# A graph network on one core: part of an edge gather issued row by row by SyncE, and a batch norm applied to transposed sums

**Profile.** One profiled execution on the slowest core, in us unless ns is written; L12 is line 12 of the kernel. 1 busy time (PEld: TensorE's weight loads), 2 busy tenths in 40 slices (PEclk: granted clock), 3 DMA queues, 4 the chain that ended last, 5 costly groups with the idle time before them and its releaser, 6 DMA issues.

```text
span 4315.7 us, 29960 instructions
## 1 busy us (share of the span) xinstructions
PE 3183.3 (74%) x9336; PEld 1799.3 (42%) x9336; DVE 1348.1 (31%) x2735; ACT 494.5 (11%) x1296; POOL 3212.4 (74%) x3352
## 2 busy tenths in 40 slices
PE   2777776777777777777788777777777777777768
PEld 2444443344443443434554343444444344344436
DVE  8842344222222222222452222222222222222227
ACT  5300000000000000000380000000000000000007
POOL 3777777777777777777777777777777777777776
PEclk7777777887878778788877778777777877877779
DMA  9233333333333333333343333333333333333337
GB/s 298 86 109 105 104 98 99 105 105 105 105 105 104 105 104 105 105 105 105 88 131 105 105 106 105 105 106 105 105 106 105 105 106 106 105 106 106 105 104 222
DMA packets 228740, 484.55 MB, mean 112 GB/s; under 512 B 63037, under 2 KB 126905, under 8 KB 228579
## 3 DMA queue, kind: packets, MB, share of 16 engines
q0 software_dynamic: 159744, 413.44, 33.6%
q1 hardware_dynamic: 68268, 69.13, 5.1%
q10 hardware_dynamic: 567, 0.00, 0.0%
HBM read 466.84 MB, written 38.49 MB: 117 GB/s over the span
## 4 chain that ended last, share of the span: by engine, by line
POOL 71%; issue 23%; DVE 3%; DMA 1%; ACT 1%; PE 1%; SPq 0%; POOLq 0%; DVEq 0%; ACTq 0%
POOL rows L435 71%; DMA rows<-in_x 1%; ACT acc L647 1%; DVE bn_stats L859 1%; PE mm_ps L606 1%; DVE work L1091 0%; DVE acc L1097 0%; DMA acc<-in_x 0%; DVE bn_mv L871 0%; DVE ln_stats L741 0%; PE agg_ps L509 0%; PE mm_ps L541 0%; DVE ln_half L728 0%; DMA rows<-node_rows,edge_ints 0%; DVE ln_bias L761 0%
## 5 line engine op out<-in xcount | busy, mean ns | idle before, releaser
L435 POOL DMA_INDIRECT rows<-node_rows,edge_ints x3328 | 3192.6, 959 | 1031.8 <-issue 1011.2
L509 PE MATMUL agg_ps<-rows,onehot 128*128 128x257 f32 (+1 forms) x6304 | 2652.8, 525 | 999.9 <-DMA rows<-node_rows,edge_ints 971.2
L509 PEld LDWEIGHTS agg_ps<-rows,onehot 128*128 128x128 f32 x6304 | 1231.2, 237 | 2268.4 <-DMA rows<-node_rows,edge_ints 2137.8
L1016 DVE SCALAR_TENSOR_TENSOR acc<-agg_ps,in_first,acc 128x257 f32 (+1 forms) x394 | 191.1, 485 | 2892.0 <-PE agg_ps L509 2888.0
L904 DVE TENSOR_TENSOR onehot<-dst_all,lane_ps 128x1024 f32<-128x1024 f32 x394 | 477.0, 1211 | 1.5 <-issue 1.5
L696 ACT ACTIVATE acc<-mm_ps,vec 128x128 f32<-128x128 f32 x392 | 122.4, 363 | 2099.9 <-PE mm_ps L541 2099.9
L541 PEld LDWEIGHTS mm_ps<-work,w_a 128*128 128x128 f32 x1568 | 334.5, 296 | 33.4 <-ACT work L690 5.1
L541 PE MATMUL mm_ps<-work,w_a 128*128 128x128 f32 x1568 | 326.9, 379 | 3.1 <-ACT work L690 2.9
L690 ACT COPY work<-tr_ps 128x256 f32<-128x256 f32 x196 | 72.9, 372 | 1597.0 <-PE tr_ps L532 1597.0
L606 PE MATMUL mm_ps<-w_b,work 128*128 128x256 f32 x784 | 176.9, 388 | 28.6 <-ACT work L709 18.9
L1016 DVE SCALAR_TENSOR_TENSOR acc<-agg_ps,in_second,acc 128x257 f32 (+1 forms) x394 | 187.7, 476 | 0.0
(11 more groups left out here) (152 smaller groups left out, 500.5 us busy)
## 6 DMA issues: line engine op xcount, KB each, us to landing
rows<-node_rows,edge_ints POOLq DMA_INDIRECT x3328, 2.7
node_rows<-acc SPq DMA_DIRECT2D x28, 896.0 KB, 7.1
acc<-in_x SPq DMA_DIRECT2D x13, 896.0 KB, 12.1
rows<-in_x SPq DMA_DIRECT2D x13, 896.0 KB, 7.4
out<-acc SPq DMA_DIRECT2D x13, 896.0 KB
acc<-in_x SPq DMA_DIRECT2D x1, 768.0 KB
rows<-in_x SPq DMA_DIRECT2D x1, 768.0 KB
out<-acc SPq DMA_DIRECT2D x1, 768.0 KB
```

The source lines that it names most:

```text
L435: pool.indirect_dma_start(tile_of(slot, j, D), None, tables[layer][:, :], bass.IndirectOffsetOnAxis(src_all[:, g * G + j:g * G + j + 1], 0 ...
L509: mm = pe.matmul(agg_ps[g % 2][:, 0:width], onehot[:, g % 2, t, :], tile_of(g % R, t, width), start=(t == 0), stop=(t == G - 1))
L1016: dve.scalar_tensor_tensor(to, agg_ps[g % 2][:, 0:width], lanes[:, g:g + 1], to, ALU.mult, ALU.add).then_inc(sums_added, 1)
```

**Old kernel.**

| what | value |
|---|---|
| median of 3 runs | 4318.41 us (4317.06 to 4318.73) |
| the profiled execution: its own time | 4317.57 us |
| the profiled execution: its span in the profile | 4315.7 us |
| mean granted TensorE clock | 0.792 |
| busy: PE, POOL, DVE, ACT | 3183.3, 3212.4, 1348.1, 494.5 us |
| mean DMA rate | 112 GB/s |

**Task.**

```python
h = jnp.maximum(_layernorm(x, axis=-1), 0.0)
# _L0_gnn_ref(h):
h = _batchnorm(h, g0, b0)                      # BN0
for W1, b1, gamma, beta, W2, b2 in layers:     # two layers
    agg = jax.ops.segment_sum(h[src], dst, num_segments=n)
    z = h + agg
    z = jax.nn.relu(_batchnorm(z @ W1 + b1, gamma, beta))
    h = jax.nn.relu(z @ W2 + b2)
x = x + jax.nn.relu(h)
```

**Modification.** In 23 groups of each layer (8, 16, 32, 40, ... 192) the last tile is no longer gathered by GpSimd. SyncE loads the 128 node numbers of that tile into registers, 32 at a time, and issues one plain DMA of 1 KB for each row, into two buffers of their own. The node numbers are copied to a place where they stand 128 in a row. BN0 is no longer applied by VectorE: ScalarE scales the transposed sum by feature while it copies it out of PSUM, and the shift enters the first product as a row of shift times weights, multiplied with a row of edge counts that TensorE transposes from the extra column. The loop of the general path, which this data does not take, is unrolled differently.

```diff
+SP_EVERY = 8
+SP_GROUPS = [g for g in range(SP_EVERY, NGR, SP_EVERY) if not PLAIN <= g < 32]
+SP_BUFS = 2
+SP_AT = 32
...
+            def fetch_rows(layer, g):
+                n = SP_GROUPS.index(g)
+                if n >= SP_BUFS:
+                    sp.wait_ge(groups_done, layer * NG + SP_GROUPS[n - SP_BUFS] + 1)
+                elif n == 0:
+                    sp.wait_ge(table_stored, 16 * NCH * (layer + 1))
...
+                for at_lane in range(0, P, SP_AT):
+                    _, found = nc.values_load_multi_w_load_instructions(
+                        sp_src[g % P:g % P + 1, g // P, at_lane:at_lane + SP_AT], engines=(mybir.EngineType.SP,),
+                        min_val=0, max_val=N - 1, skip_runtime_bounds_check_because="every source is a node")
+                    for i, node in enumerate(found):
+                        lane = at_lane + i
+                        sp.dma_start(sp_rows[lane:lane + 1, n % SP_BUFS, 0:D], tables[layer][bass.ds(node, 1), :]
+                                     ).then_inc(row_landed[layer][n % SP_BUFS], 16)
+
+            for g in SP_GROUPS[0:SP_BUFS]:
+                fetch_rows(0, g)
...
+            for g in SP_GROUPS[SP_BUFS:]:
+                fetch_rows(0, g)
...
+            for g in SP_GROUPS:
+                fetch_rows(1, g)
...
-                    for j in range(G):
+                    for j in range(TILES[g]):
...
+            def shift_product():
+
+                pe.wait_ge(bn_step, BN)
+                for k in range(KC):
+                    mm = pe.matmul(set_ps[0:1, 0:D], bn_shift[:, k:k + 1], w_a[0][:, k, :], start=(k == 0), stop=(k == KC - 1))
                 mm.then_inc(setup_products, 1)
...
-                        of = node_major[:, par, k * P:(k + 1) * P] if layer == 0 else half_block(b, k)
-                        mm = pe.transpose(tr_ps[par][:, k * P:(k + 1) * P], of, ident[:, :])
+                        mm = pe.transpose(tr_ps[par][:, k * P:(k + 1) * P], half_block(b, k), ident[:, :])
+                    if layer == 0:
+                        mm = pe.matmul(tr_ps[par][0:1, D:D + P], acc[:, b * DP + D:b * DP + D + 1], ident[:, :],
+                                       start=True, stop=True)
...
+                        if layer == 0:
+                            mm = pe.matmul(to, shift_row[0:1, o * P:(o + 1) * P], degree_row[0:1, par, :], start=False,
+                                           stop=last, skip_group_check=True)
...
+                    if layer == 0:
+
+                        act.copy(degree_row[0:1, b % 2, :], tr_ps[b % 2][0:1, D:D + P])
+                        for k in range(KC):
+                            ins = act.activation(feat_major[:, b % 2, k, :], tr_ps[b % 2][:, k * P:(k + 1) * P], ACT.Identity,
+                                                 scale=bn_scale[:, k:k + 1])
...
-                def hand_over(b, par):
-
-                    dve.wait_ge(sum_transposed, b + 1)
-                    dve.tensor_tensor(scaled[:, par, :], block_of(b), affine_rows[:, 0, :], ALU.mult).then_inc(sum_scaled, 1)
-                    dve.wait_ge(sum_scaled, b + 1)
-                    dve.scalar_tensor_tensor(node_major[:, par, :], affine_rows[:, 1, :], acc[:, bass.ds(b * DP + D, 1)],
-                                             scaled[:, par, :], ALU.mult, ALU.add).then_inc(sum_ready, 1)
```

More of the change, by code:

```diff
@@ L69 @@
 SLOT_BEFORE = [max([h for h in range(g) if SLOT[h] == SLOT[g]], default=None) for g in range(NG)]
-QUADS = NGR // R
+SP_EVERY = 8
+SP_GROUPS = [g for g in range(SP_EVERY, NGR, SP_EVERY) if not PLAIN <= g < 32]
+SP_BUFS = 2
+SP_AT = 32
+PERIOD = SP_EVERY * SP_BUFS
+ALIKE = 32
+PERIODS = (NGR - ALIKE) // PERIOD
+FILLED = [G] * (NG - 1) + [(TAIL + P - 1) // P]
+TILES = [G - 1 if g in SP_GROUPS else FILLED[g] for g in range(NG)]
 PREP_GROUPS = [(max(PLAIN, c * P), min(NGR, (c + 1) * P)) for c in range(NC_G)]
@@ L123, in build @@
         edge_tmp = work[:, NC_G * GE:2 * NC_G * GE].rearrange("p (c e) -> p c e", e=GE)
-        node_major = work[:, 0:2 * D].rearrange("p (u f) -> p u f", f=D)
-        scaled = work[:, 2 * D:4 * D].rearrange("p (u f) -> p u f", f=D)
         feat_major = work[:, 4 * D:(4 + CH) * D].rearrange("p (u k f) -> p u k f", k=KC, f=P)
@@ L130, in build @@
         work_ints = work[:, :].bitcast(I32)
+        sp_rows = work[:, 0:SP_BUFS * DP].rearrange("p (u w) -> p u w", w=DP)
+        sp_src = edge_ints[:, NG * G:NG * G + NC_G * P].rearrange("p (c e) -> p c e", e=P)
         win_dst = work_ints[:, WIN_DST:WIN_DST + WIN + 1]
@@ L187, in build @@
         diag = sb("diag", [P, 2, KC, P])
-        affine_rows = sb("affine_rows", [P, 2, D])
+        shift_row = sb("shift_row", [1, D])
+        degree_row = sb("degree_row", [1, 2, P])
         agg_ps = [pb(f"agg_ps{i}", [P, 512]) for i in range(2)]
@@ L216, in build @@
         src_ready = sem("src_ready")
+        row_landed = [[sem(f"row_landed{i}_{j}") for j in range(SP_BUFS)] for i in range(2)]
+        row_ones = sem("row_ones")
         rest_marked = sem("rest_marked")
@@ L234, in build @@
         pair_measured = sem("pair_measured")
-        sum_scaled = sem("sum_scaled")
-        sum_ready = sem("sum_ready")
         sum_transposed = sem("sum_transposed")
@@ L290, in build @@
         POOL_SETUP = 7
+        POOL_ROWS = POOL_SETUP + 1
         SETUP_CHECKED = 19
@@ L294, in build, with landed, last_landed, sp_count @@
         PREP_ROUNDS = 5
-        def landed(layer, g):
-            before = layer * SLOT.count(SLOT[g]) + SLOT[0:g].count(SLOT[g])
-            return (before + 1) * 16
+        def landed(layer, g, t):
+            fetched = [h for h in range(NG) if SLOT[h] == SLOT[g] and t < TILES[h]]
+            return (layer * len(fetched) + sum(h <= g for h in fetched)) * 16
+        def last_landed(layer, slot, t):
+            return landed(layer, max(h for h in range(NG) if SLOT[h] == slot), t)
+        def sp_count(g):
+            return 16 * P * (SP_GROUPS.index(g) // SP_BUFS + 1)
         def edge_rows(of, at, step, n, width):
@@ L341, in _ @@
                 sp.dma_start(to[PLAIN:P, 0:width], edge_rows(of, LOW, STRIDE, REST, width)).then_inc(windows_loaded, 16)
+            def fetch_rows(layer, g):
[5 more added lines that the diff above has]
+                    if layer == 0:
+                        sp.wait_ge(pool_setup, POOL_ROWS)
+                        sp.wait_ge(row_ones, 1)
+                if layer == 1 and n < SP_BUFS:
+                    last = max(h for h in SP_GROUPS if SP_GROUPS.index(h) % SP_BUFS == n)
+                    sp.wait_ge(groups_done, last + 1)
+                if layer == 0 and g >= PLAIN:
+                    sp.wait_ge(src_plain, 1 if g < P else 2)
+                for at_lane in range(0, P, SP_AT):
[8 more added lines that the diff above has]
+                fetch_rows(0, g)
             sp.wait_ge(windows_free, 1)
@@ L409, in _ @@
             assert done == POOL_SETUP
+            setup(pool.tensor_copy(sp_src, src_rows[:, :, (G - 1) * P:G * P]))
+            assert done == POOL_ROWS
             pool.wait_ge(setup_done, SETUP_FOLDED - 2)
@@ L427, in gather @@
                         pool.wait_ge(groups_done, layer * NG + before + 1)
-                    for j in range(G):
+                    for j in range(TILES[g]):
                         if before is not None and before >= NGR:
-                            pool.wait_ge(tile_landed[slot][j], landed(layer, before))
+                            pool.wait_ge(tile_landed[slot][j], landed(layer, before, j))
                         elif before is None and layer and slot >= R - 2:
-                            pool.wait_ge(tile_landed[slot][j], landed(0, max(h for h in range(NG) if SLOT[h] == slot)))
+                            pool.wait_ge(tile_landed[slot][j], last_landed(0, slot, j))
                         limits = dict(bounds_check=NPAD - 1, oob_is_err=False) if g >= NGR else {}
@@ L443, in _ @@
                 for j in range(G):
-                    pool.wait_ge(tile_landed[slot][j], landed(1, max(h for h in range(NG) if SLOT[h] == slot)))
+                    pool.wait_ge(tile_landed[slot][j], last_landed(1, slot, j))
         @block.tensor
@@ L502, in walk, with sum_tiles @@
                 width = D + 1 if layer == 0 else D
+                def sum_tiles(to, lanes_of, g, later=None):
+                    for t in range(FILLED[g]):
+                        if t < TILES[g]:
+                            at_tile = tile_of(SLOT[g], t, width)
+                            count = landed(layer, g, t)
+                            if later is None:
+                                pe.wait_ge(tile_landed[SLOT[g]][t], count)
+                            else:
+                                pe.wait_ge(tile_landed[SLOT[g]][t],
+                                           later * (landed(layer, g + PERIOD, t) - count) + count)
+                        else:
+                            buf = SP_GROUPS.index(g) % SP_BUFS
```

(73 more changed lines are left out.)

**Effect.** Run time went down by 1.5%.

The kernel takes 4253.4 us (median of 4 runs, 4248.7 to 4254.7) against 4318.6 us before; the ratio is 0.9849, 95% interval 0.9835 to 0.9862. That is 65.2 us less; 4256 us had been forecast.

The account below looks back on a forecast made before the run. The prediction took the walks to be bound by GpSimd issuing gathers. From 4318.4 us it took 57.4 us for gathers and 5 us for BN0's move, giving 4256 us, range 4238 to 4278 us.

Parts of the forecast that it names:

- 46 gathers: Both walks: one gather fewer in 23 groups of each layer, all on GpSimd's chain, 46 x 1.247 = 57.4 us.
- SyncE keeps up: Both walks: SyncE issues a row in 0.35 to 0.5 us, within the 0.61 us that GpSimd's gathers allow.
- The way to the other side: Both walks: a row costs SyncE over 0.61 us; at 0.75, about 800 us more, some 5050 us; slower: chance 0.15.
- BN0's move, 5 us forecast: Layer 0's walk: without VectorE's two operations per block, some 1,570 gathers give back up to 9 us; 5 us taken.
- both with idle time: Layer 0: ScalarE and TensorE, which get small operations from BN0's move, have idle time for them; no size given.

**Why the prediction was right.**

**The main cause.** The kernel became 65.2 us faster (4253.4 against 4318.6 us), and most of it is the gathers that SyncE took over. GpSimd issues one indirect DMA every 1.25 us in both walks and waits for nobody, so each gather taken from it shortens the walk by that much. The prediction put 46 gathers at 57.4 us. With SyncE's rows alone, VectorE applying BN0 as before, and the 3 gathers at a layer's end that feed no sum left out as in the whole change, the kernel took 4257.8 us against 4316.4 us on the same chip, 58.7 us less (ratio 0.9867, interval 0.9851 to 0.9884). Layer 1's walk, in which nothing but the rows changed, shortened from 1969.5 to 1941.1 us between its first gather and its last summed one, 28.4 us for 23 gathers. This step held.

**SyncE keeps up.** The prediction gave a row 0.35 to 0.5 us, against 0.61 us at which SyncE would set the pace, starting from 0.28 us of the nearest one-row load; what it added for the register load and the address had no row behind it. A row measured 0.48 us: 0.225 us for the DMA's issue, 0.066 us for its address, 0.07 us for the register load, the rest for gaps. That is near the top of the estimate; SyncE still had 711 us of waiting left over both walks. The way to the other side was real, only not here: with a tile in every fourth group SyncE was 68% of the chain and the kernel took 6202.7 us.

**BN0's move, 5 us forecast.** The prediction reckoned that VectorE's two operations per block slow layer 0's gathers, that up to 9 us come back without them, and took 5 us. This mechanism was right: layer 0's gathers lost 11.2 us of extra time, and their rate came up to layer 1's (401 in 500 us, after 399). What the prediction left out is the end of layer 0: "both with idle time" holds for ScalarE and TensorE during the walk, but not once the gathers are over and the last three blocks run one link after another. That stretch grew from 12.5 to 22.0 us, so that two terms of about 10 us nearly cancel. With BN0's move alone the kernel took 4314.7 us against 4316.4, 1.7 us less (ratio 0.9996, interval 0.9986 to 1.0006). On top of SyncE's rows it was worth 6.5 us by the medians (65.2 less 58.7, each against the kernel before measured beside it), with intervals that overlap. So the runs show that this term is small; whether it is nearer to 0 or to the 5 us of the sum they leave open.

**What filled the gap.** The change also leaves out, in each layer, 3 gathers of the last group that feed no sum. The prediction didn't see them. By the traces GpSimd was no longer the last to finish in two stretches: the change of layers became 1.6 us shorter, since GpSimd was by then further ahead than the dense part between the walks (batch norm, second product, store of the table), and at the end GpSimd's closing drain of 9.3 us no longer came last, 2.5 us. Without leaving out the 3 gathers it would still have come last at the end, by an estimate from the 1.30 us that each of the others there took. These terms were read from the traces and not tried by themselves. With the 28.75 us of each walk, the 11.2 and 0.9 us of layer 0 and the 9.6 us given back they make up the 63.9 us between the two profiled executions to about 0.2 us.

**Luck.** The gathers' 57.4 us were forecast well. That the whole sum, 62.3 us, came within 3 us of the 65.2 measured is in part luck: the cost of 9.6 us at the end of layer 0, which it left out, is offset by some 11 us of gains that it did not reckon with either, 7 us more in layer 0's walk and 4 us where GpSimd no longer finished last.

**What to carry to other kernels.**

When an engine is bound by issuing, price a change by the number of its instructions on the chain, and check that the engine which takes them over has a budget per item: here 0.61 us a row, of which 0.48 were used. A fill of idle time is only free while the time is idle: follow the same operations into the last stretch of a stage, where the pipeline drains and each becomes a link of the chain. Count what a change does to work that feeds nothing as well; it may be what ends a stage.

**What the runs showed of the hardware.**

A VectorE operation with both inputs in SBUF can make the gather beside it longer. In the kernel before, VectorE applied BN0 to each block by two such operations, a multiplication (line 1022) and a scale-and-add (line 1024). In its timeline (start and length in us):

```profile
1012.37 0.42 DVE L1022 TENSOR_TENSOR work<-acc,affine_rows 128x256 f32<-128x256 f32 x1
1012.47 1.14 POOL L435 DMA_INDIRECT rows<-node_rows,edge_ints  x1 [0.30 <-issue]
...
1655.61 0.48 DVE L1024 SCALAR_TENSOR_TENSOR work<-affine_rows,acc,work 128x256 f32<-128x256 f32 x1
1655.73 1.18 POOL L435 DMA_INDIRECT rows<-node_rows,edge_ints  x1 [0.30 <-issue]
```

The gather that begins inside the multiplication takes 1.14 us, the one inside the scale-and-add 1.18 us, where their neighbours take 0.95. Between 760 us and layer 0's last summed gather, 58 of 1068 gathers took over 1.0 us before, and none of 1041 after the two operations were gone. All 58 began inside one of the two, 39 in the multiplication and 19 in the scale-and-add, and each ended 0.81 to 0.82 us after the end of that operation, whenever it had begun: by these times such a gather waits until the operation is over. The Trainium skill, "SBUF — State Buffer", section "Who interferes with whom", states that a VectorE instruction with two inputs in SBUF contends with a GpSimd instruction that reads SBUF; the trace agrees, with 0.05 to 0.24 us a time here. The same section states that DMAs whose descriptors are made by hardware have no such contention. SyncE's issue times agree: with the rows alone and VectorE's two operations kept, 145 of the row issues of layer 0 fell beside one of the two and took 0.224 to 0.260 us, with the same median, 0.225 us, as the others.

The granted clock of TensorE at the end of layer 0 differed from kernel to kernel: after a first block at 0.50 it came back to 0.92 in the kernel before, stayed at 0.50 after the change, and was 1.00 and then 0.63 in the profiled execution with BN0's move alone. Four passes of the first product took 1.22 us at the lower level and 0.71 us at the upper one. Why it did not come back after the change is not shown.
